# A routed attention network in one kernel: five stages around the first attention merged into one chunked stage with two areas for sent rows, and fourteen unread products left out of a later stage

## The diff under test

**Front.** `front_phase` now projects the context for the first attention as well (keys and values with their biases), and stores the context's two parts in HBM for the stream: keys, values and context leave with the front's own DMAs.

**One stage for four.** `stable_phase` takes the place of n2, a1, n3 and r3, and of most of the sends at the head of m3. It works like the stream: per chunk, returned rows are weighed and added (DVE for chunks 0 and 1 before the items, POOL for the others between items), normalised (`ChunkNorm`), turned, split, projected to queries and stored; keys and values come ready from HBM. Items follow in order, and behind an item come the norm of finished chunks (`RowNorm`), the router's product, and the choice (`SplitChoice`) in five groups of tiles: 8, 8, 8, 4 and 4.

**Two row areas.** A token's place within its second choice is not known before all first choices are counted. First choices are therefore placed upward from the start of an expert's 1024 rows, and second choices downward from the end of a second area (`SIDE`, row 8192 on). Where the old choice waited for all tiles, a group can now be sent as soon as it is chosen: 56 sends stand in the stage, four behind each item, and 8 remain at the head of m3. m1 writes 33 blank pieces to the second area; m3 fetches each block twice, and DVE merges the two by a mask before PE turns them.

**Stream.** No stores of keys, and the fourteen products of item 4 are gone.

```diff
@@ front_phase
-        keys = k.sb("context_keys", [128, 2, S, 2, CH], F32R, here)
+        keys = k.sb("context_keys", [128, 2, S + 1, 2, CH], F32R, here)
+                sp.dma_start(k.mov_long[:, cols(c, 2 * CH)], keys[:, c % 2, S]...).then_inc(projected[c % 2].sem, 16)
+                dve.tensor_tensor(keys[:, c % 2, S, 1], stage[:, c], keys[:, c % 2, S, 0].bitcast(F32), ALU.subtract)
-                dve.tensor_tensor(k.context[:, cols(c, TPC), 1, :], stage[:, c]..., k.context[...], ALU.subtract)
@@ moe_phase
+                if blank_side and b < SIDE_BLANKS:
+                    sp.dma_start(k.in_rows[at:at + B]..., k.scratch[:, :TPB * DW]).then_inc(side_blank.sem, 16)
+                if sides:
+                    sp.dma_start(xb[:, v], k.in_rows[SIDE + b * B:SIDE + b * B + B]...).then_inc(x_in[v].sem, 16)
+            def merge(b):
+                dve.copy_predicated(xr[:, v], spread(k.side[:, b * TPB:b * TPB + TPB], DW), xb[:, v])
@@ stable_phase (new)
+            for n in range(END):                     # POOL; END = 32 items + 12
+                # the item's two copies of values, then, by n:
+                # normalise(c), add_returned(c, 0 or 2), split(c), last.normalise(c)
+                for g, (first, count) in enumerate(SPLIT):     # ((0,8),(8,8),(16,8),(24,4),(28,4))
+                    start = first + count + 7
+                    at = 2 * first + PER_ITEM * (n - start)
+                    if n >= start and at < min(2 * (first + count), STABLE_SENDS):
+                        sends(g, at, PER_ITEM)
+            # DVE: best, which, pick at items first+count+4 and +5, place at +6; then finish()
@@ network
-        norm_phase(k, "n2", routed=2)
-        attention_phase(k, "a1", "stablemax", ...)
-        norm_phase(k, "n3", router=(a["L1f_gT"], None, 8, logits(8)), rows=True, columns=False)
-        route_phase(k, "r3", 8, 2, logits(8), "softmax", blocks=32, size=256, cap=2 * N // 8)
-        moe_phase(k, "m3", "relu", 8, 2, 32, a["L1f_w"], bias=(a["L1f_b1"], b2_rows[1]), fixed=4, clear_last=True)
+        stable_phase(k, "a1", k.key_rows, first_values, a["L1x_Wq"], a["L1x_Wo"], a["L1x_bq"], a["L1x_bo"], a["L1f_gT"])
+        moe_phase(k, "m3", "relu", 8, 2, 32, ..., send=send_split, early=STABLE_SENDS, sides=True)
@@ stream_phase
-                        pe.matmul(psn[:], ..., context ...)     # fourteen, at FILL_AT = 4
```

More of the change, by code:

```diff
@@ L280, in keep_projections @@
                     act.wait_ge(projected[c % 2].sem, projected[c % 2].done(c // 2 - 1))
+                act.activation(keys[:, c % 2, S, 0], stage[:, c], ACT.Copy)
                 act.wait_ge(keyed.sem, keyed.done(c))
@@ L290, in keep_projections @@
                     if n not in biased:
-                        for b in range(S):
-                            done = act.activation(vals[:, c % 2, n, cols(b, TPV)], value_places(n, b), ACT.Copy)
+                        done = act.activation(vals[:, c % 2, n].rearrange("p t d -> p (t d)"), psv[n][:], ACT.Copy)
                 done.then_inc(value_plain.sem, 1)
@@ L310, in _ @@
                     done.then_inc(normed.sem, 1)
-                for c in chunks:
-                    act.activation(k.context[:, cols(c, TPC), 0, :], stage[:, c].rearrange("p (t q) -> p t q", q=D),
-                                   ACT.Copy).then_inc(high.sem, 1)
                 for c in BESIDE[g][1]:
@@ L352, in project @@
                 for t in range(TPC):
-                    done = pe.matmul(psv[t // TPV][:, cols(t % TPV, S * D)], stage[:, c, D * t:D * t + D], wv[:],
-                                     start=True, stop=True, skip_group_check=True)
+                    for n in range(S):
+                        done = pe.matmul(psv[n][:, cols(t, D)], stage[:, c, D * t:D * t + D], wv[:, cols(n, D)],
+                                         start=True, stop=True, skip_group_check=True)
                 done.then_inc(valued.sem, 1)
@@ L859 @@
 NBLOCKS = 96
+SIDE_BLANKS = 33
 TOP = 4
@@ L1195, in moe_phase @@
 def moe_phase(k, name, kind, E, top, blocks, w_dram, bias=None, shared=0, fixed=0, send=send_rows, early=EARLY,
-              clear_last=False, ahead=None):
+              clear_last=False, ahead=None, sides=False, blank_side=False):
     nc = k.nc
@@ L1364, in turn @@
             def turn(b):
-                pe.wait_ge(x_in[b % ROWS_IN].sem, x_in[b % ROWS_IN].done(b // ROWS_IN))
+                if sides:
+                    pe.wait_ge(merged.sem, merged.done(b))
+                else:
+                    pe.wait_ge(x_in[b % ROWS_IN].sem, x_in[b % ROWS_IN].done(b // ROWS_IN))
                 if b > 0:
@@ L1480, in keep_x @@
                 dve.tensor_copy(xt[:, b % 2], pst[:, :B]).then_inc(kept.sem, 1)
+            def merge(b):
+                if not sides or b >= blocks:
+                    return
+                v = b % ROWS_IN
+                dve.wait_ge(x_in[v].sem, x_in[v].done(b // ROWS_IN))
+                if b >= 3:
+                    dve.wait_ge(merged.sem, merged.done(b - 3))
+                dve.copy_predicated(xr[:, v], spread(k.side[:, b * TPB:b * TPB + TPB], DW), xb[:, v]).then_inc(merged.sem, 1)
             def place(b):
@@ L1485, in place @@
                 mine = slice(b * TPB, b * TPB + TPB)
-                dve.wait_ge(x_in[b % ROWS_IN].sem, x_in[b % ROWS_IN].done(b // ROWS_IN))
+                if sides:
+                    dve.wait_ge(merged.sem, merged.done(b))
+                else:
+                    dve.wait_ge(x_in[b % ROWS_IN].sem, x_in[b % ROWS_IN].done(b // ROWS_IN))
                 if b > 0:
@@ L2920, in choose, with send_split @@
                               float(3 * D), ALU.min, ALU.mult).then_inc(self.known.sem, 1)
+CAP = 1024
+SIDE = 8 * CAP
+SPARE = 2 * SIDE
+SPLIT = ((0, 8), (8, 8), (16, 8), (24, 4), (28, 4))
+STABLE_SENDS = 56
+def send_split(k, pool, m, sem):
+    first, count = next((f, n) for f, n in SPLIT if m < 2 * (f + n))
+    j, t = divmod(m - 2 * first, count)
+    i = first + t
+    pool.indirect_dma_start(k.in_rows[:], bass.IndirectOffsetOnAxis(ap=k.sent_to[:, j, i:i + 1], axis=0),
+                            k.rows[:, i], None).then_inc(sem, 16)
@@ new lines, with scale, turn @@
+class RowNorm(ChunkNorm):
+    def scale(self, act, c):
+        u = c % 2
+        act.wait_ge(self.placed.sem, self.placed.done(c))
+        for t in range(TPC):
+            last = act.activation(self.k.rows[:, c * TPC + t, :D], self.k.X[:, cols(c * TPC + t, D)], ACT.Identity,
+                                  bias=self.shift[:, u, t:t + 1], scale=self.rstd[:, u, t:t + 1])
+        last.then_inc(self.normed.sem, 1)
+    def turn(self, pe, c, psn):
+        pe.wait_ge(self.normed.sem, self.normed.done(c))
+        for t in range(TPC):
+            last = pe.transpose(psn[:, D * t:D * t + D], self.k.rows[:, c * TPC + t, :D], self.k.ident[:])
+        last.then_inc(self.turned.sem, 1)
@@ L3052, in fetch_returned @@
                 sp.dma_start(got[:, c % 2], returned_rows(k, c, 2)).then_inc(brought[c % 2].sem, 16)
-            def store_keys(c):
-                for part in range(2):
-                    sp.dma_start(mov_rows[:, c * 2 * CH + part * CH:c * 2 * CH + part * CH + CH]
-                                 .rearrange("p (t q) -> p t q", q=D),
-                                 k.context[:, c * TPC:c * TPC + TPC, part, :].bitcast(F32)) \
-                        .then_inc(mov_out[c % 2].sem, 16)
             def store_queries(C):
```

1267 lines of the change are left out of this document (744 added, 523 removed).

## The program it belongs to

```python
# x: 32 x 128 x 128 (32 items), ctx: the same shape; every block: x = x + block(layernorm(x))
def L1_xattn(query, key_value):                    # 16 heads of 8
    q, k, v = query @ Wq.T + bq, key_value @ Wk.T + bk, key_value @ Wv.T + bv
    scores = einsum('bhqd,bhkd->bhqk', q, k) / sqrt(8)
    s = where(scores >= 0, scores + 1, 1 / (1 - scores))       # stablemax
    attn = s / sum(s, axis=-1)
    return heads_together(einsum('bhqk,bhkd->bhqd', attn, v)) @ Wo.T + bo

def L1_ffn(x):                                     # 8 experts, 2 chosen, capacity 1024 rows each
    topv, topi = top_k(softmax(x @ gate_w.T), 2)
    gates = topv / sum(topv)
    # place of a token in its expert: all first choices in token order, then all second choices
    # a place >= 1024 is dropped
    h = relu(einsum('ecd,ehd->ech', dispatched, fc1_w) + fc1_b)
    return sum(gates * gathered(einsum('ech,ehd->ecd', h, fc2_w) + fc2_b))
```

## Where the time went without the edit

| what | value |
|---|---|
| three runs | 1918.33, 1924.72, 1936.78 us; median 1924.72 |
| profiled execution | 1921.19 us; its span 1919.3 us, 1.9 us lie around it |
| instructions | 35973 |
| busy in the span | PE 1488.1 us (78%), DVE 1068.6 (56%), ACT 993.6 (52%), POOL 951.4 (50%) |
| TensorE clock granted, mean | 0.874 |
| HBM traffic | 250.68 MB, mean 131 GB/s |

### Profiler output for the unedited kernel

One profiled execution on the slowest core, in us unless ns is written; L12 is line 12 of the kernel. 1 busy time (PEld: TensorE's weight loads), 2 busy tenths in 40 slices (PEclk: granted clock), 3 DMA queues, 4 the chain that ended last, 5 costly groups with the idle time before them and its releaser, 6 DMA issues. The chain is left out here.

```text
span 1919.3 us, 35973 instructions
## 1 busy us (share of the span) xinstructions
PE 1488.1 (78%) x10681; PEld 1249.4 (65%) x10681; DVE 1068.6 (56%) x3301; ACT 993.6 (52%) x2139; POOL 951.4 (50%) x1318
## 2 busy tenths in 40 slices
PE   5289933899993388887402994899999998899987
PEld 4179933688992177776402993677777776788865
DVE  8322237453224477776500223588887887555677
ACT  4234445563334387887301442477777665566643
POOL 6635523783551421120175555568443475575766
PEclk8689965899996599999555997699999998899999
DMA  7558830215663223321033643544333444476622
GB/s 291 194 161 231 231 123 14 101 45 157 213 210 106 62 85 85 104 80 33 5 114 100 234 169 109 134 132 130 95 100 100 115 134 173 138 210 175 188 69 75
DMA packets 207683, 250.68 MB, mean 131 GB/s; under 512 B 34753, under 2 KB 159057, under 8 KB 206737
## 3 DMA queue, kind: packets, MB, share of 16 engines
q1 hardware_dynamic: 186128, 203.89, 35.5%
q0 software_dynamic: 21376, 44.61, 7.0%
HBM read 152.25 MB, written 96.14 MB: 129 GB/s over the span
## 5 line engine op out<-in xcount | busy, mean ns | idle before, releaser
L1313 POOL DMA_INDIRECT out_rows<-m_yr,ids x220 | 210.5, 957 | 237.0 <-DVE ids L1491 191.3
L1437 ACT ACTIVATE m_hf<-m_psu,m_b 128x256 f32<-128x256 f32 x284 | 116.7, 470 | 292.2 <-PE m_psu L1382 292.2
L1395 PEld LDWEIGHTS m_psy<-m_raw,m_hf 128*128 128x128 f32 x1760 | 213.3, 192 | 5.5
L1395 PE MATMUL m_psy<-m_raw,m_hf 128*128 128x128 f32 x1760 | 213.7, 275 | 0.0
L1382 PE MATMUL m_psu<-m_xt,m_raw 128*128 128x256 f32 x880 | 211.9, 384 | 2.2 <-DVE m_xt L1480 1.2
L3567 DVE TENSOR_REDUCE a_mx<-a_pss 128x4 f32<-128x512 f32 x256 | 172.8, 678 | 39.2 <-PE a_pss L3309 35.5
L3480 ACT ACTIVATE Y<-a_psx 128x512 f32<-128x512 f32 x256 | 151.2, 598 | 60.3 <-PE a_psx L3326 51.7
L879 POOL DMA_INDIRECT in_rows<-Y,sent_to x128 | 139.4, 1089 | 70.6 <-issue 37.8
L1382 PEld LDWEIGHTS m_psu<-m_xt,m_raw 128*128 128x128 f32 x880 | 160.8, 193 | 20.9 <-issue 3.1
L3326 PEld LDWEIGHTS a_psx<-a_stat,a_ring 128*128 128x128 f32 x1024 | 153.9, 203 | 21.9 <-issue 10.9
L3326 PE MATMUL a_psx<-a_stat,a_ring 128*128 128x128 f32 x1024 | 162.8, 283 | 0.7 <-ACT a_stat L3472 0.2
(11 more groups left out here) (479 smaller groups left out, 3519.3 us busy)
## 6 DMA issues: line engine op xcount, KB each, us to landing
m_raw<-in_L0x_w SPq DMA_DIRECT2D x39, 512.0 KB
m_raw<-in_L0f_w SPq DMA_DIRECT2D x39, 512.0 KB
select<-in_rows SPq DMA_DIRECT2D x110, 136.0 KB
last_rows<-xn SPq DMA_DIRECT2D x24, 512.0 KB, 5.4
a_ring<-mov_long SPq DMA_DIRECT2D x384, 32.0 KB
a_stat<-stat_long SPq DMA_DIRECT2D x48, 256.0 KB
m_xr<-last_rows SPq DMA_DIRECT2D x96, 128.0 KB
out_rows<-m_yr SPq DMA_DIRECT2D x96, 128.0 KB
```

Of the source, the lines that this page charges most:

```text
L1313: pool.indirect_dma_start(k.out_rows[:], bass.IndirectOffsetOnAxis(ap=k.ids[:, n:n + 1], axis=0), yr[:, b % OUT, i], None).then_inc(y_out[ ...
L1395: last = pe.matmul(psy[b % 2][:, D * i:D * i + D], hf[:, b % 2, f * B + D * i:f * B + D * i + D], raw[:, v, UP + f * D:UP + f * D + D], st ...
L1437: last = act.activation(hf[:, b % 2, part], psu[b % 2][:, part], func, bias=b1[:, v, f:f + 1])
```

## Forecast, written ahead of the run

Bound: stages running one after another, 199 us around 239 us of items. Terms: front +15, start -24, items +25, end -90, m3 +3, stream -4, sum -75; from 1921.2 to 1846, as runs' median 1850; range 1805 to 1895.

## Timing with the edit

Run time went down by 3.0%.

Four runs of the changed kernel took 1862.49, 1863.06, 1865.28 and 1882.32 us, median 1864.17, against 1921.53 for the kernel before (four runs): a ratio of 0.9702, 95% interval 0.9631 to 0.9772. Forecast were 1850, with 1805 to 1895 as the range. The profiled execution is the slowest of the four, 1882.32 us with a span of 1880.6; why it lies 17 to 20 us above the others is a part of what follows.

The account below looks back on a forecast made before the run.

Parts of the forecast that it names:

- the items: Merged stage, first front to last addition: from 238 to 263 us, +25, 8.2 an item; bounds 7.2 and 9.2.
- the start of the stage: Merged stage, first fetch of returned rows to first front: from 67.6 to 43 us, -24; bounds 30 and 67.6.
- the end of the stage: Last addition to m3's first fetch: from 132.6 to 42.3 us, -90; bounds 33 and 58.
- The rule against the change: Sends between items: POOL's DMAs starved while DVE holds the shared ports, 22 us more, 1872 in all; chance 4%.
- the front: Front, before the first expert stage: second keys and values lengthen the product, ACT, DVE chain, +15 us; bounds 8 and 21.
- POOL's 7.5: Items 15 to 18 and 23 to 26: sends ahead of the copies PE waits for, 7.5 us; bounds 0 and 40.
- The clock's only term: First items of the merged stage: PE's low clock there, 5 us.
- 7.45 an item: Plain items: PE, ACT and DVE each near 7.0 us and waiting for the others, 7.45 an item, 238 for 32.
- The 13 us for the choice: Items 12 to 14, 20 to 22, 28 to 30: DVE's choice steps hold up PE and ACT, 13 us; bounds 0 and 17.8.
- POOL or DVE becomes the items' bound: Rival for the items: 9.2 us an item, +31, 1881 in all, as copies stand behind sends and normalisations; chance 23%.
- the stream: Stream: its fourteen fill products gone, 3.51 us of PE's time, and context stores made earlier: -4 us; bounds -8 and +5.
- The rival of a low clock throughout: Rival: PE stays at 1.2 GHz through the merged stage, 12.6 us an item, 1990 in all; chance 4%.

Follow-up runs that it names:

- e6: Changed kernel with the front storing the context's two parts a second time, 512 KB a chunk more; first fetch after the front at 123.8 us (+7.2).
- e7: Changed kernel with two more unread DVE differences for each chunk of the context in the front; first fetch after the front at 125.2 us (+8.6).
- e2: Changed kernel with all 32 sends between items moved behind the last item; items 267.1 us (-18.7), end of the stage 80.5 (+38.7), 1897.7 us in one run.
- e3: Changed kernel with ACT's scaling of a finished chunk put behind the taking of the raw result; items 276.5 us (-9.3), median 1873.12, ratio to before 0.9707.
- e8: Changed kernel with e1 and e3 together and four unread PE products in the stream at item 57; items 265.9 us, median 1851.01, ratio to before 0.9608.
- e1: Changed kernel with two sends behind an item instead of four; items 271.5 us (-14.3), median 1868.93, ratio to before 0.9678.
- e4: Changed kernel with the choice's maxima and their places worked out twice on DVE; items 292.9 us (+7.1), DVE busy 210.6 (+6.5).
- e10: As e8, but with four sends again behind each item from item 31 on; items 267.6 us, median 1857.68, ratio to before 0.9633.

## Review

### Why the prediction was right or wrong

**The whole.** Of 75 us forecast the medians show 57 (1921.53 to 1864.17), the profiled execution 38.7. The range of 90 us was wide enough for that, but the items are 23 us longer than forecast and the profiled stream 16, and only the start of the stage gives a little back. By the prediction's own sign (a granted clock under 0.9 in the items would be wrong) its account of the items failed: the clock there was 0.89.

**Right, in size and in mechanism: the end of the stage (-90.8, forecast -90), its start (-27.4, -24), m3 (+3.2, +3), the bare sends.** At the start DVE waits for POOL's half of chunk 2, as the prediction had it. At the end the rows come as forecast: twelve sends, small steps, twelve more, a change of stages of 5.5 and eight sends.

```profile
657.63 0.49 DVE L2044 BATCH_NORM_STATS2 na_bst<-X 128x6 f32<-128x128 f32 x2 [5.22 <-POOL X L2806]
972.64 0.96 POOL L2404 DMA_INDIRECT in_rows<-Y,sent_to  x1 [5.53 <-POOLq L2618]
```

That the end's sum is right to 1 us is in part luck: 5.7 us of the first twelve sends were left for 8 forecast, and 3.5 passed from the last send to the fetch for 1.3. A send between busy items took what it takes in quiet:

```profile
L2404 POOL DMA_INDIRECT in_rows<-Y,sent_to x64: 954/959/1104, 790.3 to 981.5; - x64
```

The rule against the change that the prediction weighed (the Trainium skill, SBUF — State Buffer, "SBUF: two separate sides") foretold longer sends; these 64, 32 of them between items, show none: the median is 959 ns, against 967 in the earlier trace rows. Whether DVE held the shared ports at those times no row tells. The sends did cost about what that rival feared (18.7 us for 22), but by their place ahead of the copies and not by their own length.

**Right in size, half right in mechanism: the front (+14.9, +15).** The prediction took DVE's chain for all of it and let the stores end with it. e6 and e7 show both: the last chunks are bound by the stores at 363 GB/s, and for those before the windows point to DVE. The size is in part luck too: DVE's last step came 21.9 us later (70.38 to 92.28), and 7 of these were hidden where 5 were forecast.

**Mis-sized: the items, +47.8 for +25.** Two terms failed, and the clock was left out of both. "POOL's 7.5" was the right mechanism at the right items, and its bounds of 0 to 40 held, but e2 measures 18.7: PE's waits for the copies alone are 11.1, and the sum left out that the clock falls behind some of the pauses and PE's products then take twice as long. The clock's only term was 5 us in the first items; the estimate above has up to 31 for all items.

And "7.45 an item" for plain items had the norms' work on ACT as a sum of durations only; where they stand was not looked at. One scaling per chunk stands ahead of the one ACT instruction that PE waits for, and e3 gives 9.3 for it. If the two gains added up in full, the items would be 285.8 - 18.7 - 9.3 = 257.8, against 255.5 for the forecast without its POOL term; no run has both in full, and e8, with two sends behind an item and the scaling late, got 19.9 of the 23.6 that e1 and e3 give alone. The 13 us for the choice are neither measured nor contradicted: e4 passes on all that is added there. Of the rivals "POOL or DVE becomes the items' bound", at 9.2 us an item, came nearest to the 8.9 measured, and its ground, copies behind sends, is what Q shows; but neither engine is full (POOL is busy 147.29 of 285.80 us, DVE 204.04).

**Wrong: the stream, +11.6 for -4, in the profiled execution.** The fill's removal gave what it should: the stream's additions come 3.3 us earlier from item 4 to item 51, counted from its first score. At item 57 the long spell of low clock takes more than that back; in e6 and e7, with the same stream and a short spell, the stream and the last experts take 740.0 and 740.7 us, 2.7 and 2.0 under before. The three other runs of the changed kernel lie 17 to 20 us below the profiled one, and the record has their mean clock: 0.887 and 0.888, against 0.878. By that (2 x what the clock lacks of 1.00 x the span, an estimate) they spent some 40 us less at 0.50, about what a long spell at item 57 has over a short one (some 50 against 10). Where these us lie is not shown, as only a profiled run has rows. Nor need the fill's removal cause the long spell: the pauses at item 57 and the fall of the clock behind them are in the trace of before too, with a short spell.

**The rival of a low clock throughout** was worth its 4%: the items ran at 0.89, not at 0.50. A low clock behind single pauses, which is what the rows show, was no rival of the prediction.

### What to carry to other kernels

When work is put between the items of a loop, its busy time is not its price: look for the one instruction on that engine that another engine stands for, and put the new work behind it, in small pieces. Where the granted clock falls behind a stall of PE, add what the next products lose by it; here it fell behind some stalls and not behind others of the same length, so this part is a range. And where a wait is taken from one engine, read the list of waits again before counting the gain: the next one may be as long.

### What the runs showed of the hardware that was not expected

After a pause the clock granted to PE stayed at 0.50 for between 7 and some 50 us with PE busy without a gap, in kernels with the same code at the same place (at item 57 of the stream; and at the stream's start, 14 us behind the last pause in e8 and 48 in e10). A long spell costs 12 to 15 us of the stream's scores (426 against 414 in e6 and e7, 425.4 in e10 against 410.8 in e8). That such spells make the greater part of the spread between runs fits the mean clocks on record, but is not shown. At item 57 the clock fell in all nine profiles with two pauses of about half a us, before's among them; it didn't fall in e2, nor in the four kernels with four unread products, which leave one pause of 0.32 to 0.35.
